# Four graph layers: relational scores from three quarters of the products, the fourth quarter turned

## The edit

For each relation the second product covers only the columns 128 to 255, so the lower left quarter of the scores (rows 128 to 255, columns 0 to 127) isn't computed. By the symmetry it is the upper right quarter turned. `adj_turned` (TensorE) turns the lower left quarter of adj, and `relations_back` (VectorE) writes it in place into the kept copy of adj, after every other reader of that copy. `pick` reads the first half of a relation's upper product and the upper right quarter a second time, through an access pattern with a fourth dimension (`twice`). After the fourth pick `rel_back` (TensorE) turns the quarter that was picked with the turned mask, and `leaky` runs in three parts, the last of them from PSUM. The blocks of all engines are put in another order (lags, banks and the cut of the cycle differ), the two masks of the graph attention layers are kept three deep and made earlier, and the feed-forward weights are loaded into the tile `hid`.

```diff
-R_R1, ..., R_PRT, R_PEN, R_HID = 2, 2, 2, 2, 2, 1, 2, 1, 1, 1, 1, 1
+R_R1, ..., R_PRT, R_PEN, R_HID = 2, 2, 2, 2, 2, 1, 2, 1, 1, 1, 3, 1
...
+        def twice(b):
+            t = b[:, 0:P]
+            return bass.AP(t.tensor, t.offset, [list(t.ap[0]), [P, 2], [P, 2], [1, P]])
...
 def leaky(g):                                   # ScalarE
     act.wait_ge(rel_picked, g.done(RELS))
+    act.wait_ge(filled["rel_back"], g.done())
...
-    act.activation(e_t["rel"][:], u_t["rel"][:, g.place(R_U)], ACT.Prelu, alpha=SLOPE).then_inc(leaky_done, 1)
+    u, e = u_t["rel"][:, g.place(R_U)], e_t["rel"]
+    act.activation(e[:, 0], u[:, 0], ACT.Prelu, alpha=SLOPE)
+    act.activation(e[:, 1, P:N], u[:, 1, P:N], ACT.Prelu, alpha=SLOPE)
+    act.activation(e[:, 1, 0:P], bank("rel_back")[:, 0:P], ACT.Prelu, alpha=SLOPE).then_inc(leaky_done, 1)
...
+def relations_back(g):                          # VectorE
+    dve.wait_ge(filled["adj_turned"], g.done())
+    dve.wait_ge(edges_done, g.done())
+    dve.wait_ge(pen_ready[1], g.done())
+    dve.wait_ge(pen_ready[3], g.done())
+    dve.tensor_copy(adj_b[:, g.place(R_ADJ), 1, 0:P], bank("adj_turned")[:, :].bitcast(BF16)[:, 0:P])\
+        .then_inc(emptied["adj_turned"], 1)
...
 def relation(g, r):                             # VectorE
-    dve.wait_ge(adj_kept, g.done())
+    dve.wait_ge(emptied["adj_turned"], g.done())
...
 def pick(g, r):                                 # VectorE
-    dve.copy_predicated(u_t["rel"][:, g.place(R_U)], rel_is[:, r],
-                        bank(use)[:, :].rearrange("p (t n) -> p t n", t=T)).then_inc(rel_picked, 1)
+    dve.copy_predicated(u_t["rel"][:, g.place(R_U)].rearrange("p t (c n) -> p t c n", c=T),
+                        rel_is[:, r].rearrange("p t (c n) -> p t c n", c=T),
+                        twice(bank(use))).then_inc(rel_picked, 1)
...
+def adj_turned(g):                              # TensorE
+    bank_free("adj_turned", g)
+    pe.wait_ge(adj_kept, g.done())
+    pe.transpose(bank("adj_turned")[:, :].bitcast(BF16)[:, 0:P], adj_b[:, g.place(R_ADJ), 1, 0:P], identb[:])\
+        .then_inc(filled["adj_turned"], 1)
+def rel_back(g):                                # TensorE
+    bank_free("rel_back", g)
+    pe.wait_ge(rel_picked, g.done(RELS))
+    turn(bank("rel_back")[:, 0:P], u_t["rel"][:, g.place(R_U), 1, 0:P]).then_inc(filled["rel_back"], 1)
...
 def rel_scores(g, r):                           # TensorE
-    for t in range(T):
-        ins = pe.matmul(bank(use)[:, t * N:(t + 1) * N], hTa[:, r, t * P:(t + 1) * P],
-                        hT_t["rel"][:, g.place(2)], start=True, stop=True)
-    ins.then_inc(rel_filled, 1)
+    h = hT_t["rel"][:, g.place(2)]
+    pe.matmul(bank(use)[:, 0:N], hTa[:, r, 0:P], h, start=True, stop=True)
+    pe.matmul(bank(use)[:, N:N + P], hTa[:, r, P:N], h[:, P:N], start=True, stop=True).then_inc(rel_filled, 1)
```

TensorE's new order from the relational products on (lag in brackets):

```diff
...
     rel_scores(at(7), 3)
     gat_logits(1, at(6))
+    turned_chunk(at(4), 5)
     scores_chunk(at(3), 6)
     turn_rows("tail_turned", "ln1", at(5))
     probs("gat3", at(8))
+    turned_chunk(at(4), 6)
+    rel_back(at(7))
     scores_chunk(at(3), 7)
+    hidden(at(5), 1)
+    adj_turned(at(6))
+    hidden(at(5), 0)
...
```

More of the change, by code:

```diff
@@ L29 @@
 USES = (
-    ("hidden1", 6, 1), ("hidden0", 6, 0), ("gat3_out", 9, 2), ("gat1_probs", 7, 1), ("ffn_out", 6, 0),
-    ("neg_max", 4, 2), ("gat1_out", 7, 1), ("rel_probs", 8, 0), ("rel_out", 8, 2), ("front_turned", 2, 1),
-    ("adj_both", 2, 0), ("o_turned", 5, 2), ("rel_turned", 7, 0), ("qk", 2, 1), ("ctx_turned", 5, 0),
[4 rows of a table removed]
+    ("qk", 2, 1), ("o_turned", 5, 0), ("rel_turned", 7, 2), ("gat3_turned", 8, 0), ("ctx_turned", 5, 2),
[4 rows of a table added]
+    ("gat1_probs", 6, 2), ("ffn_out", 5, 0), ("neg_max", 3, 1), ("gat1_out", 6, 2), ("rel_probs", 7, 0),
+    ("front_turned", 1, 1), ("rel_out", 7, 0), ("adj_both", 1, 2),
 )
@@ L47 @@
 R_X0, R_ADJ, R_X0B, R_H0B, R_PEN0, R_STACK, R_V = 2, 8, 6, 4, 4, 4, 4
-R_R1, R_X1B, R_R2, R_X, R_VALS, R_Y, R_YREL, R_U, R_PR, R_PRT, R_PEN, R_HID = 2, 2, 2, 2, 2, 1, 2, 1, 1, 1, 1, 1
+R_R1, R_X1B, R_R2, R_X, R_VALS, R_Y, R_YREL, R_U, R_PR, R_PRT, R_PEN, R_HID = 2, 2, 2, 2, 2, 1, 2, 1, 1, 1, 3, 1
 class Graph:
@@ L116, in gnn_kernel @@
         wo_in = sb("wo_in", [P, P])
-        w1_in = sb("w1_in", [P, FT, P])
-        w2_in = sb("w2_in", [P, FT, P])
         g1w_in = sb("g1w_in", [P, P])
@@ L146, in gnn_kernel @@
         adj_b = sb("adj_b", [P, R_ADJ, T, N], BF16)
+        PEN_RING = {1: R_PEN, 3: R_PEN}
         edge_b = sb("edge_b", [P, 2, T, N], BF16)
@@ L181, in gnn_kernel @@
         hid = sb("hid", [P, R_HID, FT, N])
+        w1_in = hid[:, 0, :, 0:P]
+        w2_in = hid[:, 0, :, P:2 * P]
         r2 = sb("r2", [P, R_R2, T, D])
@@ L228, in gnn_kernel @@
         emptied = {n: sem(f"emptied_{n}") for n in
-                   ("adj_both", "v", "ctx_turned", "o_turned", "front_turned", "tail_turned",
+                   ("adj_both", "adj_turned", "v", "ctx_turned", "o_turned", "front_turned", "tail_turned",
                     "gat1_turned", "rel_turned", "gat3_turned", "neg_max", "hidden0", "hidden1",
@@ L279, in gnn_kernel @@
                   "gat1_logits": (u_done["gat1"], 2), "gat3_logits": (u_done["gat3"], 2),
-                  "gat1_out": (x_done["rel"], 1), "rel_out": (x_done["gat3"], 1), "gat3_out": (elu_done, 1)}
+                  "gat1_out": (x_done["rel"], 1), "rel_out": (x_done["gat3"], 1), "gat3_out": (elu_done, 1),
+                  "rel_back": (leaky_done, 1)}
         x_d = x.rearrange("b (t p) d -> b p t d", p=P)
@@ L368, in iteration @@
             def iteration(at):
-                load_adj(at(0))
+                store_parts(at(3))
+                restack(at(3))
+                stack_max(at(4))
                 load_x(at(1))
                 store(at(9))
-                store_parts(at(2))
-                restack(at(2))
-                stack_max(at(3))
+                load_adj(at(0))
             sp.dma_start(x0[:, 0], x_d[0]).then_inc(x_loaded[0], 16)
@@ L540, in iteration @@
             def iteration(at):
[L541 to L548, removed]
+                h_offset(at(2))
                 x1_gain(at(5))
                 x1_offset(at(5))
-                h_offset(at(2))
-                clear_pick(at(6))
                 scales("front", at(1))
-                x_offset(at(1))
-                x4_end(at(8))
                 scales("ln2", at(5))
                 scales("rel", at(6))
+                y2_gain(at(5))
+                tail_end(at(5))
+                scales("gat3", at(7))
+                x4_end(at(8))
+                clear_pick(at(6))
+                x_offset(at(2))
+                scales("gat1", at(5))
+                part2(at(1))
+                part3(at(1))
+                scales("ln1", at(4))
+                keep_adj(at(0))
             run(iteration)
@@ L574, in _ @@
             first(ln2b_b[:], wide(ln2_b))
-            second(w1_in[:], W1.rearrange("(f p) d -> p f d", p=P))
-            second(w2_in[:], W2.rearrange("o (f p) -> o f p", p=P))
+            second(w1_in, W1.rearrange("(f p) d -> p f d", p=P))
+            second(w2_in, W2.rearrange("o (f p) -> o f p", p=P))
             second(g1w_in[:], gat1_W)
@@ L777, in iteration @@
             def iteration(at):
[L778 to L798, removed]
+                part1(at(2))
+                normalise("gat3", at(8))
                 turned("rel", at(7))
-                normalise("gat3", at(8))
                 scaled_heads(at(7), 0)
-                part1(at(2))
                 turned("gat3", at(8))
@@ L805, in iteration @@
                 scaled_heads(at(7), 1)
-                scaled_heads(at(7), 2)
+                exps(at(4), 2)
                 gat_values("gat3", at(8))
-                exps(at(4), 2)
-                values0(at(2))
                 exps(at(4), 3)
@@ L812, in iteration @@
                 gat_logits("gat3", at(8))
+                values0(at(2))
                 turned("gat1", at(6))
+                scaled_heads(at(7), 2)
+                exps(at(4), 4)
                 scaled_heads(at(7), 3)
+                probs("gat3", at(8))
+                gat_values("gat1", at(6))
                 normalise("ln1", at(5))
-                gat_values("gat1", at(6))
-                probs("gat3", at(8))
                 gat_logits("gat1", at(6))
+                tail_turned(at(5))
+                probs_turned("gat3", at(8))
+                leaky(at(7))
+                probs("gat1", at(6))
+                hidden(at(5), 1)
+                hidden(at(5), 0)
+                elu_exp(at(8))
+                probs_turned("gat1", at(6))
+                probs("rel", at(7))
+                exps(at(4), 5)
+                normalise("front", at(1))
+                exps(at(4), 6)
+                probs_turned("rel", at(7))
+                exps(at(4), 7)
+                normalise("ln2", at(5))
+                turned("front", at(1))
+                copy_o(at(4))
```

(122 more changed lines are left out.)

## The computation

```python
def _edge_scores(h, a_k):
    e = jnp.einsum('bid,bjd->bij', h * a_k[:, 0], h)
    return leaky_relu(e, negative_slope=0.2)
scores = where(adj == 1, e_0, NEG_INF)      # adj[i, j] picks one of four relations
scores = where(adj == 2, e_1, scores)
scores = where(adj == 3, e_2, scores)
scores = where(adj == 4, e_3, scores)
alpha = softmax(scores, axis=-1)
return einsum('bij,bjd->bid', alpha, h)
```

## The kernel as it stood

| | |
|---|---|
| runs | 915.77, 917.79, 917.60 us; median 917.6 us |
| profiled execution | 914.22 us, span 912.4 us |
| TensorE busy | 837.2 us (92%), 6360 matmul records |
| TensorE weight loads | 654.0 us (72%) |
| VectorE busy | 737.0 us (81%) |
| ScalarE busy | 735.0 us (81%) |
| GpSimd busy | 491.4 us (54%) |
| chain that ended last | TensorE 74%, VectorE 9%, issue 7%, DMA 3% |

### Its profile

The page is one execution under the profiler, slowest core; times in us unless marked ns, Lnnn a source line. Parts: engine busy times, 40 slices in busy tenths (PEclk is TensorE's granted clock), DMA queues, the critical chain, the costliest instruction groups (busy, mean ns, idle before and its releaser), DMA issues.

```text
span 912.4 us, 23531 instructions
## 1 busy us (share of the span) xinstructions
PE 837.2 (92%) x6360; PEld 654.0 (72%) x6360; DVE 737.0 (81%) x3093; ACT 735.0 (81%) x1793; POOL 491.4 (54%) x1129
## 2 busy tenths in 40 slices
PE   3478999999999999999999999999999999998753
PEld 2346677787777877877877778787778777776542
DVE  4646788999988989989999988899999998866541
ACT  1135788999998998988998989999889989888652
POOL 3224566556656556565566565565655665444311
PEclk9569999999999999999999999999999999999885
DMA  4432222222222232322122222332232211100000
GB/s 121 100 92 72 70 70 77 75 56 76 63 68 66 59 77 77 78 77 77 54 68 75 65 66 61 76 77 77 77 77 54 77 58 38 37 8 7 6 7 11
DMA packets 91538, 57.63 MB, mean 63 GB/s; under 512 B 10897, under 2 KB 87185, under 8 KB 91409
## 3 DMA queue, kind: packets, MB, share of 16 engines
q1 hardware_dynamic: 90016, 55.29, 22.8%
q10 hardware_dynamic: 1392, 0.85, 0.3%
HBM read 39.07 MB, written 16.78 MB: 61 GB/s over the span
## 4 chain that ended last, share of the span: by engine, by line
PE 74%; DVE 9%; issue 7%; DMA 3%; SPq 2%; ACT 2%; POOL 2%; DVEq 0%; POOLq 0%; ACTq 0%
PE small L1149 11%; PE small L1407 10%; PE small L1381 8%; PE small L1343 6%; PE small L1331 6%; PE st_ps L1282 5%; PE s_ps L1254 5%; PE o_ps L1298 5%; PE st_ps L1284 5%; PE small L1231 3%; DVE u_rel L1042 2%; DVE e_gat L1018 2%; DVE masked L938 2%; PE small L1357 2%; PE small L1320 2%
## 5 line engine op out<-in xcount | busy, mean ns | idle before, releaser
L938 DVE CUSTOM_DVE_ANT_0 masked<-s_ps,pen 128x256 bf16<-128x256 f32 x512 | 192.0, 417 | 12.7 <-PE s_ps L1254 12.7
L653 ACT ACTIVATE pT<-st_ps 128x512 f32<-128x512 f32 x256 | 145.1, 596 | 17.4 <-PE st_ps L1284 17.2
L1381 PE MATMUL small<-hT_rel,hTa 128*128 128x256 f32 x512 | 135.0, 387 | 1.7 <-ACT vals_gat L706 1.0
L1042 DVE COPY_PREDICATED u_rel<-rel_is,small 128x512 f32<-128x512 uint16 x128 | 93.6, 731 | 26.1 <-PE small L1381 24.1
L1254 PE MATMUL s_ps<-ks,qs 96*128 96x256 bf16 x512 | 95.4, 280 | 8.0 <-DMA ks<-scratch_dram 6.4
L1284 PE MATMUL st_ps<-qs,ks 98*128 98x256 bf16 x512 | 99.4, 275 | 0.0
L1282 PE MATMUL st_ps<-pen,identb 128*128 128x512 bf16 x256 | 99.2, 387 | 0.0
L1381 PEld LDWEIGHTS small<-hT_rel,hTa 128*128 128x128 f32 x512 | 88.7, 193 | 11.9 <-DVE u_rel L1042 1.8
L1018 DVE CUSTOM_DVE_ANT_0 e_gat<-u_gat,pen 128x256 f32<-128x256 f32 x128 | 70.1, 584 | 11.1 <-ACT u_gat L719 11.1
L1298 PE MATMUL o_ps<-pT,v_aug 128*32 128x256 f32 x1024 | 76.2, 392 | 1.0 <-ACT pT L653 1.0
L1284 PEld LDWEIGHTS st_ps<-qs,ks 98*128 98x128 bf16 x512 | 50.9, 99 | 34.7 <-issue 1.9
(11 more groups left out here) (157 smaller groups left out, 2216.9 us busy)
## 6 DMA issues: line engine op xcount, KB each, us to landing
scratch_dram<-parts SPq DMA_DIRECT2D x32, 384.0 KB, 2.4
qs<-scratch_dram SPq DMA_DIRECT2D x192, 64.0 KB, 2.9
ks<-scratch_dram SPq DMA_DIRECT2D x192, 64.0 KB, 3.0
adj_i<-in_adj_dram SPq DMA_DIRECT2D x32, 256.0 KB, 2.8
x<-in_x_dram SPq DMA_DIRECT2D x32, 128.0 KB, 2.7
out_dram<-x SPq DMA_DIRECT2D x32, 128.0 KB, 2.6
w_in<-in_L_gnn_W_dram ACTq DMA_DIRECT2D x2, 256.0 KB, 5.7
qs<-mT SPq DMA_DIRECT2D x32, 8.0 KB
```

Of the source, the lines that this page charges most:

```text
L653: act.activation(pT[:, s % 4], st_ps[:, s % 2], ACT.Exp, scale=QK_SCALE).then_inc(exp_done, 1)
L938: ins = dve.tensor_tensor_reduce(masked[:, t, i], s_ps[:, t, i], pen0[:, g.place(R_PEN0), t], -1.0, -LOWEST, ALU.add, ALU.min, mx[:, g.pla ...
L1042: dve.copy_predicated(u_t["rel"][:, g.place(R_U)], rel_is[:, r], bank(use)[:, :].rearrange("p (t n) -> p t n", t=T)).then_inc(rel_picked, 1)
L1381: ins = pe.matmul(bank(use)[:, t * N:(t + 1) * N], hTa[:, r, t * P:(t + 1) * P], hT_t["rel"][:, g.place(2)], start=True, stop=True)
```

## Expected

TensorE's stream was taken to set the pace: 0.87 us saved less at most 0.22 us for turns, net 0.65 to 0.7 us per graph, 21 to 22 us over 32, some given back; 898 us, 8 in 10 between 880 and 914.

## Timing with the edit

Run time went down by 1.6%.

The changed kernel takes 901.77 us (901.25 to 902.26), the kernel before 916.85 us on the same chip: a ratio of 0.9836 with a 95% interval of 0.9819 to 0.9853, about 15 us less.

What follows compares the result with a forecast made beforehand.

Steps and rivals of the forecast that it cites:

- The products' gain: Second product of each relation on TensorE: 128 instead of 256 columns saves 0.22 us, four times a graph 0.87 us.
- The turns: Two added TensorE turns per graph, rel_back and adj_turned: 0.11 us each, together at most 0.22 us.
- The forecast's strongest way to a slower kernel: At rel_back, behind the last pick, TensorE waits over 0.9 us per graph: about 925 us; slower given 0.13.
- TensorE's stream sets the pace: Between 400 and 600 us: TensorE busy 198.86 us of 200, VectorE and ScalarE 181, so TensorE paces.
- The new block order may lose or win some tenths; a small loss: Re-placed blocks of the kernel: some tenths of a microsecond per graph lost or won, counted as a small loss.
- ScalarE and VectorE at 95% will give some of the gain back as waits: Leaky in three parts (0.6 us more per graph) and VectorE's 0.2 us copy: both about 95% of 24.3 us, causing waits.
- Fill and drain stay: Start and end of the pipeline: fill and drain left as they are, no change counted.

## Review

### Why the forecast of 898 us was right in size, and where it was not

**The main cause.** The 15 us come from the shorter float32 products, and they arrive only because the blocks were re-placed. Four measurements show it: the new order alone 918.5 us against 917.4 of before (no gain), the shorter products alone in the old order 915.8 against 917.3 (1.6 us), both together without the turns 896.1 us, the full change 901.8 us. Put back to full length in the new order, the products cost some 24 us (926.5 us). As steps: the order +1.1 us, the products -22.4 us, the turns +5.7 us, together 15.6 us against the 15.1 us measured at once. In the period of one graph, which fell from 25.07 to 24.32 us, the same steps are -0.18, -0.71 and +0.14 us.

**The products' gain was sized right, given the new order.** 128 columns less were put at 0.22 us per relation, 0.87 us per graph; the trace after shows 0.65 us for a relation instead of 0.87, and the period moved by 0.84 us when the products alone were lengthened again. The forecast of 27.8 us for 32 graphs measured 22 to 25 us.

**The turns** were put at up to 0.22 us per graph, 7 us; they are 0.18 us in the trace, and without them the kernel was 5.7 us faster. The forecast's strongest way to a slower kernel, TensorE standing at the turn back of the scores until the last pick is done, did not come: no idle time lies ahead of that turn in the trace after.

**"TensorE's stream sets the pace" was wrong for the kernel before.** TensorE's records covered 99.4% of the middle there, but it already waited 0.30 us per graph, half of it hidden under the length of a record (1.17 us from the third relation's products to the logits of gat1, instead of 0.87). It waited for VectorE, which had to pick the second relation's scores before TensorE could turn the logits of gat1 into the same PSUM bank. The pace was a loop of waits. TensorE's attention output lets VectorE add the first residual (515.34 us); 4.84 us later VectorE starts the second pick (520.18); 0.78 us later TensorE turns the logits (520.96); 19.45 us of TensorE's stream later comes the next attention output and with it the next first residual. The sum is 25.07 us. That alone would prove nothing, since any events one graph apart sum to the period; what shows the loop is the waiting. With the shorter products alone in the old order TensorE waited 0.93 us per graph instead of 0.30 at that place, and the period stayed at 25.06 us. Three of the four shorter products lie between the first residual and the logits, a stretch that VectorE's and GpSimd's work sets: the first pick did come 0.15 us earlier, but the masked maxima of gat3 (a row maximum under the edge mask) ahead of the second pick, slowed beside GpSimd, ended no earlier. The fourth lies behind the logits, and a second wait for a pick took 0.16 of its 0.22 us. With the turns added there too, the kernel took 935.5 us: the loop's other parts stayed as they were and TensorE's stretch grew by some 0.5 us, with the turns and a wait of 0.21 us for two exchanged banks in it.

**"The new block order may lose or win some tenths; a small loss" missed its part.** As a number it holds (order alone +1.1 us, inside its noise). But the order is what frees the loop. The logits of gat1 now stand behind the fourth relation's products and use another bank, and the way from the first residual to the second pick shrinks from 4.84 to 3.66 us (504.79 to 508.45 in the trace after); VectorE then waits 0.21 us for TensorE ahead of that pick, where TensorE had waited for VectorE. With the order alone the masked maxima of gat1 and gat3 take 419 ns in the mean instead of 609 before, four per graph, 0.76 us. In the full change they are back at 534 ns, but the slow one (0.92 us) comes after the fourth pick, where TensorE's records leave no gap. Which part of the new order it takes (the bank, the place of the logits, or VectorE's own order) was not tested apart.

**"ScalarE and VectorE at 95% will give some of the gain back as waits" was for the most part wrong.** ScalarE's leaky rectifier in three parts cost 0.34 us more, not 0.6; VectorE stood at 90% and ScalarE at 94% in the middle of the kernel after, and TensorE was busy 200.00 of 200 us. The period fell by 0.75 us where 0.65 to 0.7 was forecast, but 0.18 us of that is the order's; products and turns gave 0.57 us. That is some 0.1 us per graph less than forecast; it shows as no idle time of TensorE, and what took it is open. The Trainium skill, Perfetto Trace Analysis, "Identifying the Most-Contended Engine", says to optimize the engine of highest occupancy first, and to judge TensorE's headroom by MFU (the share of its peak rate that it uses) and its weight-load share, not by its matmul share. In the middle of the kernel before TensorE led by matmul share (99.4%) and by weight loads stood at 79%, behind VectorE and ScalarE at 91%. Cutting the same work from TensorE moved the time by 0.2% in the old order and by 2.4% in the new one, so no share of one engine foretold the gain here.

**Luck.** That 898 and 901.8 us lie so close is in part luck. The forecast knew nothing of the loop, which eats almost all of the gain in the old order; the change happened to bring the order that removes it, which the forecast had counted as a small loss.

**"Fill and drain stay" was wrong.** They grew from 310.8 to 316.05 us. The forecast had left the pipeline's fill and drain, what lies outside 24 periods in the middle, as they were. The order alone adds some 9 us (320.1 us, single executions), the turns 2.6 us, and the shorter products take about 6 us off (321.8 us with them back at full length). This, not waits in the middle, is why the change falls short of 32 times the 0.75 us of the period, 24 us. Why the order lengthens fill and drain was not followed up.

### What to carry to other kernels

A busy share of 99% doesn't show that an engine alone sets the period of a pipelined kernel: records that overlap can cover a wait, as they did with half of the 0.30 us here. Compare the step from one start to the next with what the same instruction costs elsewhere, and follow one wait after another from graph to graph until the chain comes back to where it began. That its pieces sum to the period proves nothing; that each begins as soon as the one before it ends does. Where such a loop runs through another engine, cutting work in one engine becomes a wait in it until the order (here, which bank waits for which pick, and what runs beside what) is changed as well; test the cut alone and the order alone. Price fill and drain apart from the period.

### What the runs showed of the hardware

- The masked maximum of VectorE with both inputs in SBUF takes 0.41 us when GpSimd is idle or works on tiny tiles (128x2), and in the old order took 0.82 to 1.03 us while GpSimd read whole tiles (128x512). It then ended 0.28 us after the GpSimd instruction. The same operation with its first input in PSUM kept 0.40 to 0.43 us throughout. The Trainium skill, SBUF — State Buffer, "Who interferes with whom", says that a VectorE instruction with two SBUF inputs contends with a GpSimd instruction that reads SBUF, and that one with at most one SBUF input, outside VectorE's two-port modes, does not: the traces agree. Its cost here is 0.19 us per masked maximum in the mean (609 against 419 ns), and in the old order it lay in the loop.
- A float32 turn of 128 by 128 costs 0.11 to 0.12 us from start to start, a float32 product of 128 columns 0.22 us in two records, so turning a quarter is about half as dear as computing it.
